# Loads, weight preparation and the second batch's first tiles reordered in the opening of an audio tower layer

## What was changed

The SyncE queue loads gamma first, in one transfer that is broadcast to both halves of the partitions, then one half of the token weights (the other half stays on the ScalarE queue), then x, beta and the bias. The transfer of batch 0's group statistics (`move_stats(0)`) goes from the ScalarE queue to the SyncE queue, ahead of the loads of the other weights. TensorE first runs seven products of the identity that nobody reads, then `column_sums`, and only then transposes x. Two of the eight low parts of the token weights move from GpSimd to VectorE. GpSimd does two mask steps instead of six before them. Batch 1's x is transposed, kept and split earlier, and the turning of W_v and W_o goes into `step(0)`, together with the waits for their parts.

```diff
@@ -75,6 +75,7 @@
...
 FIRST = 12
+LOW_BY_POOL = 6
 GATE_ROWS = ((0, FIRST * HEADS), (FIRST * HEADS, B * HEADS))
@@ -333,12 +334,16 @@
...
 
+            def load_factor(dst, factor):
+                return sp_.dma_start(dst[:], factor.rearrange("(d t) -> d t", t=PATCH).unsqueeze(0)
+                                     .to_broadcast([2, DIN, PATCH]))
+
+            load_factor(gam_raw, tok_gamma).then_inc(s["gamma_in"], 16)
+            sp_.dma_start(wraw[DIN:P], tok_W.rearrange("(d k t) o -> t d k o", k=KC, t=2)[1]).then_inc(s["tok_w_in"], 16)
             load_x(0)
-            for t2 in range(2):
-                half = slice(DIN * t2, DIN * t2 + DIN)
-                sp_.dma_start(gam_raw[half, :], tok_gamma.rearrange("(d t) -> d t", t=PATCH)).then_inc(s["factors_in"], 16)
-                sp_.dma_start(bet_raw[half, :], tok_beta.rearrange("(d t) -> d t", t=PATCH)).then_inc(s["factors_in"], 16)
+            load_factor(bet_raw, tok_beta).then_inc(s["beta_in"], 16)
             sp_.dma_start(tok_b_wide[:], tok_b.partition_broadcast(P)).then_inc(s["tok_b_in"], 16)
+            move_stats(0)
             for m, w in enumerate((W_q, W_k, W_aw)):
@@ -423,6 +428,10 @@
...
                     mm(bank(6), w1h[:, 0, 0:P], w1h[:, 0, :], start=True, stop=True)
+
+            def keep_warm(n):
+                for _ in range(n):
+                    mm(bank(6, P), ident[:], ident[:], start=True, stop=True)
 
@@ -495,7 +504,11 @@
...
                         if isinstance(b, int) and b == 0 and j == 0:
-                            pe.wait_ge(s["tokw_lo"], KG * half + k + 1)
+                            n = KG * half + k
+                            if n < LOW_BY_POOL:
+                                pe.wait_ge(s["tokw_lo"], n + 1)
+                            else:
+                                pe.wait_ge(s["tokw_lo_v"], n + 1 - LOW_BY_POOL)
                         at = j * P + half
@@ -524,6 +537,9 @@
...
                     pe.wait_ge(s["xlo_done"], b + 1)
+                if first and j == 0:
+                    pe.wait_ge(s["wsplit_lo"], 7)
+                    pe.wait_ge(s["out_lo"], 1)
 
@@ -533,6 +549,8 @@
...
                         between()
+                    if m == 2 and first and j == 0:
+                        pe.wait_ge(s["wsplit_lo"], 8)
                     three(bank(4 + m), [(xnT_h[:, c, j * P:j * P + P], xnT_l[:, c, j * P:j * P + P],
@@ -581,8 +599,11 @@
...
                     if first:
+                        turn_weights(6)
                         transpose_xn(b)
                     tokenise(b + 1, 1)
+                    if first:
+                        turn_weights(7)
                 if not first:
@@ -593,27 +614,24 @@
...
 
+            keep_warm(7)
+            column_sums()
             transpose_x(0, 0)
-            column_sums()
+            beta_row()
             transpose_x(0, 1)
-            beta_row()
             turn_weights(0)
...
             turn_weights(2)
+            transpose_x(1, 0)
             tokenise(0, 1)
...
             turn_weights(3)
-            transpose_x(1, 0)
-            for n in range(4, 7):
-                turn_weights(n)
+            turn_weights(4)
+            transpose_x(1, 1)
+            turn_weights(5)
             multiply_out()
-            transpose_x(1, 1)
-            turn_weights(7)
-            pe.wait_ge(s["wsplit_lo"], 8)
-            pe.wait_ge(s["out_hi"], 1)
-            pe.wait_ge(s["out_lo"], 1)
             step(0, first=True)
@@ -770,9 +788,7 @@
...
             af = nc.scalar.activation
-            for t2 in range(2):
-                act.dma_start(wraw[DIN * t2:DIN * t2 + DIN], tok_W.rearrange("(d k t) o -> t d k o", k=KC, t=2)[t2]
-                              ).then_inc(s["tok_w_in"], 16)
+            act.dma_start(wraw[0:DIN], tok_W.rearrange("(d k t) o -> t d k o", k=KC, t=2)[0]).then_inc(s["tok_w_in"], 16)
             act.dma_start(wg_sb[:], wg).then_inc(s["router_in"], 16)
@@ -894,21 +910,20 @@
...
             keep_xT(0, 0)
-            act.wait_ge(s["gst_done"], 1)
-            act.dma_start(gst_next[0:P - 1, :, :], gst[1:P, :, :]).then_inc(s["gst_moved"], 16)
-            act.dma_start(gst_next[P - 1:P, 0, :], gst[0:1, 1, :]).then_inc(s["gst_moved"], 16)
-            keep_xT(0, 1)
             for k in range(KC):
                 token_weights_hi(k)
-            for n in range(4):
+            keep_xT(0, 1)
+            for n in range(3):
                 weights_hi(n)
             keep_xT(1, 0)
-            for n in range(4, 7):
-                weights_hi(n)
+            weights_hi(3)
+            weights_hi(4)
+            keep_xT(1, 1)
+            weights_hi(5)
             out_weights_hi()
-            keep_xT(1, 1)
+            weights_hi(6)
+            split_xn(0)
             weights_hi(7)
-            split_xn(0)
             step(0, first=True)
@@ -1038,24 +1053,35 @@
...
 
-            def spread_factors():
-                dve.wait_ge(s["factors_in"], 64)
+            def spread_gamma():
+                dve.wait_ge(s["gamma_in"], 16)
                 for t2 in range(2):
...
                     ts(gam[half, :], gam_raw[half, t2::2], WS, None, ALU.mult).then_inc(s["factors_done"], 1)
-                    copy(bet[half, :], bet_raw[half, t2::2]).then_inc(s["factors_done"], 1)
                 for g_ in (gT_h, gT_l):
...
                 nc.vector.memset(gst_next[:], 0.0).then_inc(s["factors_done"], 1)
+                dve.wait_ge(s["factors_done"], 5)
+                ts(gamma_wide, wide(gam[:], [P, KC, P]), -1.0 / (KC * P), None, ALU.mult).then_inc(s["gamma_wide_ready"], 1)
+
+            def spread_beta():
+                dve.wait_ge(s["beta_in"], 16)
+                for t2 in range(2):
+                    half = slice(DIN * t2, DIN * t2 + DIN)
+                    copy(bet[half, :], bet_raw[half, t2::2]).then_inc(s["factors_done"], 1)
                 dve.wait_ge(s["factors_done"], 7)
-                ts(gamma_wide, wide(gam[:], [P, KC, P]), -1.0 / (KC * P), None, ALU.mult).then_inc(s["gamma_wide_ready"], 1)
                 copy(beta_wide, wide(bet[:], [P, KC, P])).then_inc(s["beta_wide_ready"], 1)
 
-            def centre_weights():
+            def centre_weights(ks):
                 dve.wait_ge(s["colsum_ready"], 1)
-                for k in range(KC):
+                for k in ks:
                     stt(wfull[:, k, :], wraw[:, k, :], gam[:, k:k + 1], bank(4, D), ALU.mult,
                         ALU.add).then_inc(s["wfull_ready"], 1)
+
+            def token_weights_lo():
+                for k in range(LOW_BY_POOL, KC):
+                    dve.wait_ge(s["tokw_hi"], k + 1)
+                    tt(wtok_l[:, k, :], wfull[:, k, :], wtok_h[:, k, :], ALU.subtract).then_inc(s["tokw_lo_v"], 1)
 
@@ -1409,52 +1435,52 @@
...
             dve.wait_ge(s["consts"], 1)
-            spread_factors()
+            spread_gamma()
             group_stats(0)
+            router_norms()
+            spread_beta()
+            centre_weights(range(4))
             split_xT(0, 0)
-            router_norms()
+            centre_weights(range(4, KC))
+            router_scale()
+            token_weights_lo()
+            split_xT(0, 1)
             patch_sums(0)
...
             patch_variance(0)
-            router_scale()
-            centre_weights()
-            split_xT(0, 1)
             token_bias()
...
             weights_lo(1)
+            group_stats(1)
             dve.wait_ge(s["tok_bias_done"], 1)
...
             hidden_stats(0, 0)
-            group_sums(1, 0)
             hidden_aggregates(0)
-            group_sums(1, 1)
             hidden_variance(0)
+            split_xT(1, 0)
             hidden(0, 1)
-            group_aggregates(1)
-            hidden_stats(0, 1)
             router_weights()
             weights_lo(3)
+            split_xT(1, 1)
+            weights_lo(4)
+            hidden_stats(0, 1)
+            hidden_normal(0, 0)
             hidden_aggregates(1)
-            hidden_normal(0, 0)
             hidden_variance(1)
-            split_xT(1, 0)
-            weights_lo(4)
+            weights_lo(5)
+            out_weights_lo()
             hidden_normal(0, 1)
-            weights_lo(5)
             patch_sums(1)
+            patch_parts()
+            patch_square()
+            patch_variance(1)
             weights_lo(6)
-            patch_parts()
-            out_weights_lo()
-            split_xT(1, 1)
-            patch_square()
-            weights_lo(7)
-            patch_variance(1)
-            dve.wait_ge(s["misc_in"], 16)
             dve.wait_ge(s["misc_in"], 16)
             split_xn(0)
+            weights_lo(7)
             step(0, first=True)
@@ -1744,22 +1770,24 @@
...
 
-            for q in range(6):
+            for q in range(2):
                 mark_chunk(q)
...
             ptt(wg_norm[:, 1:2], wg_norm[:, 0:1], plus_half[:], ALU.pow).then_inc(s["router_root"], 1)
-            patch_root(0)
-            for k in range(KC):
```

(12 more changed lines are left out.)

## What the kernel has to compute

```python
p = _patchify(x)                      # 16 x 255 tokens, 1024 wide (16 steps x 64 inputs, stride 8)
mu = jnp.mean(p, axis=-1, keepdims=True)
var = jnp.mean(jnp.square(p - mu), axis=-1, keepdims=True)
h = jnp.einsum('bnk,kd->bnd', (p - mu) * jax.lax.rsqrt(var + EPS) * gamma + beta, W) + b
h = h + attn(_layernorm(h))           # q, k, alpha: 256 -> 512; v, o: 256 -> 256; a scan over 255 tokens
h = h + ffn(_layernorm(h))            # each token goes to one of 8 experts, 256 -> 512 -> 256, by a router
```

## Baseline

| | |
|---|---|
| time, median of 3 runs | 555.9 us (555.88 to 555.95) |
| the profiled execution: its own time, its span | 557.67 us, 555.9 us |
| PE busy, share of the span | 511.1 us (92%) |
| DVE busy, share of the span | 452.1 us (81%) |
| ACT and POOL busy | 230.7 us (42%), 193.6 us (35%) |
| mean granted TensorE clock | 0.98 of full speed |
| first matmul of `step(0)` | at 37.15 us |

### Profiler output for the unedited kernel

One profiled execution on the slowest core, in us unless ns is written; L12 is line 12 of the kernel. 1 busy time (PEld: TensorE's weight loads), 2 busy tenths in 40 slices (PEclk: granted clock), 3 DMA queues, 4 the chain that ended last, 5 costly groups with the idle time before them and its releaser, 6 DMA issues. The chain is left out here.

```text
span 555.9 us, 12523 instructions
## 1 busy us (share of the span) xinstructions
PE 511.1 (92%) x3425; PEld 367.9 (66%) x3425; DVE 452.1 (81%) x1178; ACT 230.7 (42%) x447; POOL 193.6 (35%) x285
## 2 busy tenths in 40 slices
PE   2989999999999999999988879999768999999992
PEld 1876667766677766777654668777336777777771
DVE  2668889888889888898899898999947888888881
ACT  1335454564545554546635422122104444444440
POOL 7552322312232213223122112222142666666642
PEclk9999999999999999999998998999979999999998
DMA  9411112122122121121123123443521222222320
GB/s 242 130 38 39 59 57 76 38 76 76 38 76 65 48 76 54 59 76 38 38 54 97 38 84 99 112 115 85 230 79 30 80 79 86 74 75 77 84 56 1
DMA packets 34997, 42.14 MB, mean 76 GB/s; under 512 B 8514, under 2 KB 26163, under 8 KB 34704
## 3 DMA queue, kind: packets, MB, share of 16 engines
q1 hardware_dynamic: 24908, 27.06, 16.0%
q0 software_dynamic: 3744, 9.34, 5.8%
q10 hardware_dynamic: 6308, 5.28, 3.3%
HBM read 32.97 MB, written 9.59 MB: 77 GB/s over the span
## 5 line engine op out<-in xcount | busy, mean ns | idle before, releaser
L520 PE MATMUL banks<-proj,xnT_h 128*128 128x512 f16 x384 | 114.4, 379 | 1.6 <-DVE early L1205 1.6
L501 PE MATMUL banks<-early 128*128 128x256 f16 x768 | 86.8, 273 | 2.5 <-DVE wo_l L1034 2.5
L501 PEld LDWEIGHTS banks<-early 128*128 128x128 f16 x768 | 75.0, 98 | 11.3 <-DVE wo_l L1034 2.7
L520 PE MATMUL banks<-proj,xnT_l 128*128 128x512 f16 x192 | 72.8, 379 | 0.0
L520 PEld LDWEIGHTS banks<-proj,xnT_h 128*128 128x128 f16 x384 | 37.6, 98 | 37.7 <-DVE early L1205 2.1
L1827 POOL DMA_INDIRECT vo<-token_rows,vo x39 | 40.1, 1027 | 56.8 <-DVE proj L1663 38.1
L749 PE MATMUL banks<-w2h,vo 128*128 x312 | 57.5, 273 | 0.2 <-DVE vo L1638 0.2
L730 PE MATMUL banks<-w1h,vo 128*128 x156 | 53.7, 385 | 2.7 <-DVE vo L1631 2.7
L988 ACT ACTIVATE vo<-banks 128x256 f16<-128x256 f32 x39 | 15.0, 384 | 84.5 <-PE banks L717 80.7
L1765 POOL TENSOR_TENSOR w1l<-stage,w1h 128x512 f32 (+1 forms) x16 | 18.9, 1184 | 83.5 <-ACT w1h L871 83.5
L1648 DVE TENSOR_TENSOR rows<-banks,rows 128x512 f32<-128x512 f32 x39 | 27.0, 691 | 23.7 <-PE banks L730 23.7
(11 more groups left out here) (256 smaller groups left out, 1254.5 us busy)
## 6 DMA issues: line engine op xcount, KB each, us to landing
early<-in_x SPq DMA_DIRECT2D x16, 512.0 KB, 3.2
stage<-in_W SPq DMA_DIRECT2D x32, 256.0 KB, 2.9
early<-lam_by_chunk SPq DMA_DIRECT2D x32, 68.0 KB
token_rows<-rows ACTq DMA_DIRECT2D x16, 129.0 KB, 2.5
early<-lam_by_head SPq DMA_DIRECT2D x16, 128.0 KB, 3.1
rows<-in_b SPq DMA_DIRECT2D x1, 2048.0 KB, 7.0
token_rows<-rows ACTq DMA_DIRECT2D x16, 112.9 KB, 2.1
vo<-in_tok_W ACTq DMA_DIRECT2D x2, 512.0 KB, 7.4
```

What stands on the lines that cost most here:

```text
L501: last = mm(bank(2 + j, D), x_[:, k, at:at + P], w[:, KG * half + k, :], start=(half == 0 and k == 0 and x_ is gT_h and w is wtok_h), stop ...
L520: last = mm(dst, a, c, start=(i == 0), stop=(i == n - 1))
```

## On the chip

New time over old: 0.9978, so close to no change.

The changed kernel takes 555.56 us (median of 20 runs, 553.36 to 556.69) against 556.18 us for the kernel before (20 runs beside it). The ratio is 0.9978, 95% interval 0.9969 to 0.9987: faster by 0.2%, about 1.2 us, where 6.1 us were forecast. The ratio is an estimate over the single executions and not the quotient of the two medians, which differ by 0.6 us.

What follows compares the result with a forecast made beforehand. The prediction took TensorE to set the pace: 4.8 and 1.8 us made 6.6; 6.6 + 2.5 - 2 left 7.1 us, less 1 us for VectorE, so 555.9 - 6.1 = 549.8 us, range 547.2 to 552.6.

Steps and rivals of the forecast that it cites:

- That the kernel ends earlier by what `project(0, 0)` moves forward: Step 0's projection, starting at 42.84 us before: with TensorE setting the pace, its earlier start was to shorten the kernel equally.
- That turning W_v and W_o inside the step only moves TensorE's work: Opening and step 0: moving the turnings inside removes a 2.48 us wait from the path and only relocates TensorE's work.
- `column_sums`, the first products with the token weights, from about 7.3 us: Opening: with gamma first, the token weights' transfer binds, so these products start 4.8 us earlier than 12.10 us.
- 1.8 us from the seven identity products that nobody reads: Ahead of `column_sums`: they were to recover 1.8 of a possible 3.1 us lost by its running at about half rate.
- 2.5 us from the last split's wait ahead of `tokenise(1, 0)`: Ahead of step 0: the 2.48 us wait for the last split was to leave the path.
- 2 us of waiting for batch 1's x, landing near 22 us: Opening: x queues behind the held weights' loads, while TensorE and VectorE want it near 20 us, costing 2 us.
- 1 us back for VectorE: Opening: two more low parts and all of batch 1's work in a shorter stretch were to cost 1 us.
- The sum: Whole kernel: 7.1 us gained less 1 us for VectorE, so 555.9 - 6.1 = 549.8 us.

## Afterwards

### Why the prediction missed

The main cause of the small gain is a wait that the change made behind the stretch that it shortened. The first matmul of step 0 (the first pipeline step, which tokenises batch 1) starts 4.9 us earlier in one trace of the changed kernel and 4.2 us in the other (37.15 to 32.22 and 32.98 us), and from there it takes 4.0 and 5.7 us longer up to the tokenise of the third batch. The 4.0 us are a new hold of 2.6 us, in which TensorE waits for VectorE, and VectorE first for W_o's high part and then for GpSimd, 0.9 us for the two weight turnings that moved in, and 0.5 us of smaller stops, 0.3 us of them for W_o's low part; the other 1.7 us are products at half rate behind the hold. With both of the waits behind the hold cut (GpSimd's masks done earlier, W_o's low part taken later) TensorE waited 0.37 us and the kernel took 553.49 us, where the changed kernel took 556.18 us beside it.

Nor does the small gain that was measured have to come from the opening. In the kernel before, the third batch's tokenise starts at 53.2 us in both traces. It starts at 52.27 and 54.74 us in the changed kernel, at 54.09 us with the identity products left out and at 53.37 us with the statistics moved later: no earlier on the average, though all three kernels are 0.2 to 0.3% faster. What lies behind it is 1.9 to 3.2 us shorter in these four traces (499.5 to 500.6 us against 502.5 and 502.7 us), at a granted clock of 0.97 to 0.98 between 280 and 430 us against 0.94. The executions without a trace point the same way. Of 32 of the changed kernel, ten had a mean granted clock of 0.984 or more and took 552.75 to 555.41 us, the others 554.67 to 558.24 us; of the 74 of the kernel before whose clock is on record, four had it. What makes the clock differ there is open.

- **That the kernel ends earlier by what `project(0, 0)` moves forward.** This is the step that failed. It took an earlier start of batch 0's first projection in step 0 for an earlier end. (The reading under it is off by one slice too: the third of the 40 slices, 27.8 to 41.7 us, reads 8 and not 9.) In the two traces the projection moved 4.1 and 3.3 us forward; the next tokenise moved 1.0 us forward in the one and 1.5 us back in the other. That TensorE was busy in the kernel before said that nothing behind it was late at the old pace; it did not say that VectorE and GpSimd could feed it 4 us sooner. GpSimd's masks and constants had been done just ahead of the root for batch 1 (43.03 us, root at 43.76 us with an idle GpSimd before it); with that root wanted earlier, batch 0's second root a microsecond later (33.83 against 32.76 us) and three mask steps behind it instead of two, GpSimd came last. Taking W_o's low part later, and nothing else, left the time where it was (ratio 0.9969 against 0.9973 and 0.9978); moving two mask steps ahead, and nothing else, brought 2.1 us (2.0 us by the ratios, whose intervals just overlap), of which up to 1.7 us can be the clock behind the hold, as it fell in the changed kernel's trace beside it and not here.
- **That turning W_v and W_o inside the step only moves TensorE's work.** Missed. W_o's low part stands in VectorE's program order ahead of batch 1's rows, and it can't be taken before TensorE has turned W_o, behind two tokenise halves: VectorE stood 2.21 us. The forecast took 1 us for all of VectorE's part in the shorter stretch.
- **`column_sums`, the first products with the token weights, from about 7.3 us.** Mis-sized: 9.68 us. Gamma was there at 6.73 us, so the weights do bind, as forecast, but they came 2.4 us later than forecast. x, issued right behind them, is a part of that: with x held back `column_sums` started at 8.66 us, and at 9.08 to 9.81 us in the seven traces with these loads as the change has them. The 1.4 us from 7.3 to 8.66 us are there without x. And the kernel with x held back was slower (558.73 us, ratio 1.0029), as batch 1's x came 0.6 to 2.4 us later at the end of that chain and step 0 with it (34.02 us).
- **1.8 us from the seven identity products that nobody reads.** Missed. `column_sums` took 6.14 us instead of 6.73, and 5.55 us with the products left out; leaving them out cost nothing (ratio 0.9977). They end 4.2 us before the weights arrive.
- **2.5 us from the last split's wait ahead of `tokenise(1, 0)`.** Right: that wait is 0.19 us now.
- **2 us of waiting for batch 1's x, landing near 22 us.** The mechanism is right, the size is off: it landed at 23.9 to 25.6 us in the traces where VectorE waited for it and x of batch 0 was not held, and there step 0 starts 7.8 us behind it. With the weights' loads freed from waiting for batch 0's x, batch 1's x was no limit any more, and step 0 started at 31.84 us, 0.4 us before the better of the two traces.
- **1 us back for VectorE.** Mis-sized, and laid to the wrong thing: in the trace with both waits cut VectorE has the same work and TensorE waits 0.37 us. The cost was not the amount of work but two waits in its order, 2.21 and 1.41 us.
- **The sum.** The forecast start of `project(0, 0)` was 36.7 us (42.84 - 6.1), the measured one 38.77 us: 2.1 us of the miss lie in front of it in the better trace, the rest in the hold behind it and in the clock. How often the clock falls in executions without a trace is open.

Of the clock the Trainium skill has a page, "TensorE: Matmul & The Clock Gate", whose section "HAM oscillation — how this bites in real kernels" tells of a kernel whose waits between bursts bring the gated clock back to half, so that each burst starts slow. The traces agree in kind: behind 2.6 us of idle the granted clock read 0.59 between 49 and 52 us in one trace, and behind waits of 0.4 us it read 1.00. Half rate followed 2.6 us of idle in four traces of five, and the 2.5 us ahead of step 0 in neither trace of the kernel before.

### What to carry to other kernels

An opening shortened in front is only worth what the slowest feeder lets through at its end: before counting a gain, look at how much slack each other engine has where the busy engine takes over, and here it was 0.5 us on GpSimd. When a piece of work is moved into a later stage, follow its consumer in the other engines' program order, where an in-order wait holds everything behind it. When two waits stand behind one another, cut them alone and together: VectorE's for W_o alone showed nothing, GpSimd's alone 2.1 us, both 2.7 us. And compare more than one trace of each kernel: the first pair here showed 3.0 us of gain, 2.0 us of it from a stretch without any edit.

### What the runs showed of the hardware

A wait of 2.6 us inside a stretch that is otherwise busy was enough for half rate in four of five traces (0.50 to 0.67 between 49 and 52 us, in one 0.53 between 46 and 49 us), and cost up to 1.7 us; two waits of 1.3 and 1.4 us in place of it, or one of 1.1 us, left the granted clock at 1.00. So did the wait of 2.5 us ahead of step 0 in both traces of the kernel before: the length of the wait alone does not say it. In the first 15 us of most of these traces the profile's granted clock reads 1.00 as well, though sixteen products of `column_sums` take 6.14 us and sixteen of the same shape soon behind them 3.62 us: there the durations, not the clock column, tell the rate. In the trace with only the masks moved, where `column_sums` starts at 9.81 us and takes 6.68 us, the column does show it: 1.00 from 6 to 9 us, 0.50 from 12 to 15 us. And products that do nothing were of use only where they fill the gap itself: ten of them in the hold kept the clock at 1.00 in the one trace taken, seven of them 4.2 us ahead of the work did not measurably quicken it.
